# Expert stage of a four-layer fp32 kernel: who makes the masks, where fillers stand, how wide the first layer is

## The diff under test

VectorE now makes `pm` of all four blocks, each in one operation, directly behind the marking of that block, and a sum and reciprocal of each block by itself; the maxima of blocks 2 and 3 come in between. POOL keeps only the four diagonals. ScalarE's order of exponentials and copies is changed to suit. Ahead of the first turn one filler over 256 columns replaces two over 512; two fillers over 256 columns are new ahead of the first layer, and one ahead of the second. Each first-layer matmul runs over 64 columns, its own 32 and the 32 of its neighbour, whose results are not read.

```diff
-BUSY_EXPERTS = (2, 1, 1, 3)
+BUSY_EXPERTS = (1, 2, 1, 3)
 # POOL
-                def mark(j):
-                    pool.wait_ge(S("moe_rep"), j + 1)
-                    link(pool.tensor_scalar(rep[:, j, :], rep[:, j, :], LOWEST, None, ALU.is_equal))
-                    link(pool.tensor_tensor(pm[:, j, :], rep[:, j, :], ex[:, j, :], ALU.mult))
-                    pool.sem_inc(S("pm_a"), 1)
                 def diagonal(j):
-                    pool.wait_ge(S("moe_sum"), j // 2 + 1)
+                    pool.wait_ge(S("moe_sum"), j + 1)
...
-                mark(0)
-                diagonal(0)
-                mark(1)
-                for j in range(1, 4):
+                for j in range(4):
                     diagonal(j)
 # TensorE
-                keep_busy(BUSY_EXPERTS[0], 0)
+                keep_busy(BUSY_EXPERTS[0], 0, 2 * P)
...
-                    pe.wait_ge(S("pm_a" if j < 2 else "pm_b"), j % 2 + 1)
+                    pe.wait_ge(S("pm"), j + 1)
...
+                keep_busy(BUSY_EXPERTS[1], 3, 2 * P)
                 pe.wait_ge(S("pooled"), 2)
                 for e in range(E):
-                    last = full(bank[:, 2 + e % 2, e // 2 * B:(e // 2 + 1) * B], w1[half, e // 2, :],
-                                pool_[half, e // 2, :])
+                    last = full(bank[:, 2 + e % 2, e // 2 * 2 * B:(e // 2 + 1) * 2 * B], w1[half, e // 2, :],
+                                pool_[half, e // 2:e // 2 + 2, :])
                 last.then_inc(S("expert_ps"), 1)
+                keep_busy(BUSY_EXPERTS[2], 0, 2 * P)
 # ScalarE
             expert_exp(0)
+            expert_exp(1)
             expert_tokens(0)
-            expert_exp(1)
+            expert_exp(2)
             expert_tokens(1)
-            expert_exp(2)
+            expert_pmt(0)
             expert_exp(3)
+            expert_pmt(1)
             expert_tokens(2)
-            expert_pmt(0)
-            expert_pmt(1)
             expert_pmt(2)
 # VectorE
+                def expert_pick(j):
+                    dve.wait_ge(S("moe_rep"), j + 1)
+                    dve.scalar_tensor_tensor(out=pm[:, j, :], in0=rep[:, j, :], scalar=LOWEST, in1=ex[:, j, :],
+                                             op0=ALU.is_equal, op1=ALU.mult).then_inc(S("pm"), 1)
                 expert_max(0)
                 expert_max(1)
-                expert_max(2)
-                expert_mark(0)
-                expert_max(3)
-                expert_mark(1)
-                expert_sums(0)
-                expert_mark(2)
-                expert_mark(3)
-                expert_sums(1)
-                for j in (2, 3):
...
+                for j in range(4):
+                    expert_sum(j)
+                    expert_mark(j)
+                    if j < 2:
+                        expert_max(j + 2)
+                    expert_pick(j)
```

More of the change, by code:

```diff
@@ L484, in build @@
         pmt = cut(1024).rearrange("p (j h n) -> p j h n", j=4, h=2)
-        pool_ = cut(E // 2 * B).rearrange("p (e b) -> p e b", e=E // 2)
+        pool_ = cut((E // 2 + 1) * B).rearrange("p (e b) -> p e b", b=B)
         hid = cut(E * B).rearrange("p (two e b) -> p two e b", two=2, b=B)
@@ L550, in pooled_to @@
         def pooled_to(q, par):
-            return pool_[64 * par:64 * par + C, :, q:B:NQ].rearrange("p e g -> p g e")
+            return pool_[64 * par:64 * par + C, 0:E // 2, q:B:NQ].rearrange("p e g -> p g e")
         def pooled_of(q, par):
@@ L680, in experts @@
                     link(pool.memset(pool_[64 * par + C:64 * par + C + 1, :, :], 1.0))
-                def mark(j):
-                    pool.wait_ge(S("moe_rep"), j + 1)
-                    link(pool.tensor_scalar(rep[:, j, :], rep[:, j, :], LOWEST, None, ALU.is_equal))
-                    link(pool.tensor_tensor(pm[:, j, :], rep[:, j, :], ex[:, j, :], ALU.mult))
-                    pool.sem_inc(S("pm_a"), 1)
+                    link(pool.memset(pool_[64 * par:64 * par + C, E // 2, :], 0.0))
                 def diagonal(j):
-                    pool.wait_ge(S("moe_sum"), j // 2 + 1)
+                    pool.wait_ge(S("moe_sum"), j + 1)
                     link(pool.tensor_scalar(share_d[:, j, :], ident, mo[:, 8 + j:9 + j], None, ALU.mult))
                     pool.sem_inc(S("share_d"), 1)
-                mark(0)
-                diagonal(0)
-                mark(1)
-                for j in range(1, 4):
+                for j in range(4):
                     diagonal(j)
@@ L1539, in _ @@
             act.wait_ge(S("expert_ps"), HID_PS)
-            act.activation(hid.rearrange("p two e b -> p two (e b)"), bank[:, 2:4, 0:E // 2 * B], ACT.Gelu)\
+            act.activation(hid[:, :, :, :], bank[:, 2:4, :].rearrange("p two (e k b) -> p two e k b", k=2, b=B)[:, :, :, 0, :], ACT.Gelu)\
                 .then_inc(S("hid"), 1)
@@ L1940, in expert_mark, with expert_sum @@
                                       imm_value=LOWEST).then_inc(S("moe_rep"), 1)
[L1942 to L1945, removed]
+                def expert_sum(j):
+                    dve.wait_ge(S("moe_exp"), j + 1)
+                    dve.reciprocal(mo[:, 8 + j:9 + j], mo[:, 4 + j:5 + j]).then_inc(S("moe_sum"), 1)
+                def expert_pick(j):
+                    dve.wait_ge(S("moe_rep"), j + 1)
+                    dve.scalar_tensor_tensor(out=pm[:, j, :], in0=rep[:, j, :], scalar=LOWEST, in1=ex[:, j, :],
+                                             op0=ALU.is_equal, op1=ALU.mult).then_inc(S("pm"), 1)
                 expert_max(0)
                 expert_max(1)
-                expert_max(2)
-                expert_mark(0)
-                expert_max(3)
-                expert_mark(1)
-                expert_sums(0)
-                expert_mark(2)
-                expert_mark(3)
-                expert_sums(1)
-                for j in (2, 3):
-                    dve.wait_ge(S("moe_rep"), j + 1)
-                    dve.scalar_tensor_tensor(out=pm[:, j, :], in0=rep[:, j, :], scalar=LOWEST, in1=ex[:, j, :],
-                                             op0=ALU.is_equal, op1=ALU.mult).then_inc(S("pm_b"), 1)
+                for j in range(4):
[4 more added lines that the diff above has]
+                    expert_pick(j)
                 dve.wait_ge(S("xtok_ps"), 4)
```

## What the kernel has to compute

```python
def _L2_ffn_ref(x, gate_w, gate_b, weight1, weight2):      # 32 batch rows, 256 tokens, 32 channels
    logits = jnp.einsum('bsd,ed->bse', x, gate_w) + gate_b
    probs = jax.nn.softmax(logits, axis=1)                  # over the tokens
    vals, idx = jax.lax.top_k(probs.transpose(0, 2, 1), K)  # K = 8 tokens of each expert
    ...
    pooled = jnp.einsum('bked,bke->bed', gathered, topv)
    h = jax.nn.gelu(einsum([pooled, 1], weight1))           # 33 -> 128 of each expert
    out = einsum([h, 1], weight2)                           # 129 -> 32
    ...
    return outputs.at[batch, flat_idx].add(out * topv)
```

## Baseline

| what | value |
|---|---|
| median of three runs | 381.66 us (379.14 to 382.67) |
| the profiled execution | 379.56 us, span 377.7 us, mean granted clock 0.961 |
| share of the span that TensorE / VectorE / ScalarE / POOL were busy | 90% / 60% / 50% / 20% |
| granted TensorE clock in 40 slices | 9 or more of ten in all but four: one of 8, two of 5 (the 31st and 32nd), the last |
| expert stage, chain of waits: first logit matmul | starts at 273.86 us |
| ... first mask on POOL begins / block 1's turn on TensorE begins | 277.01 us / 282.66 us |
| ... pooled result complete | 291.77 us |
| ... Gelu begins | 297.22 us |
| ... second layer | 1.91 us from 297.87 us |
| ... fillers and products back, until VectorE's first addition to x | 4.51 us from 299.78 us |
| one diagonal on POOL | 608 ns |
| two filler matmuls over 512 columns at full clock (each runs as two passes) | 1.88 us |

### Profiler output for the unedited kernel

How to read it: one execution, slowest core, us unless ns; L and a number is a source line. 1 busy time by engine, 2 the same in 40 slices (tenths; PEclk the granted TensorE clock), 3 DMA queues, 4 the chain that set the end, 5 groups by cost and what they waited for, 6 DMA issues and landing times.

```text
span 377.7 us, 9524 instructions
## 1 busy us (share of the span) xinstructions
PE 340.7 (90%) x4050; PEld 228.1 (60%) x4050; DVE 225.6 (60%) x460; ACT 190.0 (50%) x415; POOL 74.9 (20%) x80
## 2 busy tenths in 40 slices
PE   8979999999998989889889897999979999999990
PEld 2445565656646888647554495377448754763790
DVE  5689767789848321358568746634351275245894
ACT  2897788988866300164836364702543215033560
POOL 4037778866610001000000000000060000000000
PEclk9999999999999999899999999999995599999996
DMA  9950000000070000020000000000000000000004
GB/s 251 121 176 3 2 3 2 3 3 2 3 154 16 3 3 3 4 56 2 2 2 0 1 2 3 0 2 2 0 0 2 0 3 0 2 2 1 2 0 114
DMA packets 7570, 8.95 MB, mean 24 GB/s; under 512 B 3856, under 2 KB 6816, under 8 KB 7200
## 3 DMA queue, kind: packets, MB, share of 16 engines
q1 hardware_dynamic: 5862, 7.28, 9.0%
q10 hardware_dynamic: 1664, 1.05, 0.9%
HBM read 5.70 MB, written 1.05 MB: 18 GB/s over the span
## 4 chain that ended last, share of the span: by engine, by line
PE 64%; DVE 16%; ACT 11%; issue 5%; POOL 1%; ACTq 0%; DVEq 0%; POOLq 0%
PE bank L709 28%; PE bank L1144 6%; PE bank L284 6%; PE bank L278 5%; PE bank L1071 4%; PE bank L1082 3%; PE bank L910 2%; ACT lnv L383 2%; PE bank L934 2%; PE bank L1205 2%; ACT rs L388 2%; DVE arena L1852 1%; DVE xn L370 1%; PE bank L823 1%; PE bank L811 1%
## 5 line engine op out<-in xcount | busy, mean ns | idle before, releaser
L377 ACT ACTIVATE sq<-bank 128x512 f32<-128x512 f32 x33 | 19.5, 593 | 62.2 <-PE bank L278 50.0
L709 PE MATMUL bank<-xn,sb_w_attn 128*128 128x512 f32 x64 | 34.5, 621 | 3.0 <-DVE attn_scratch L1613 1.8
L284 PE MATMUL bank<-sq,sb_consts 128*128 128x512 f32 x66 | 34.8, 611 | 0.6 <-ACT sq L377 0.3
L383 ACT ACTIVATE lnv<-bank 128x512 f32<-128x512 f32 x33 | 19.7, 597 | 30.3 <-PE bank L284 30.2
L629 POOL COPY arena<-arena 64x512 f32<-64x512 f32 (+1 forms) x32 | 32.9, 1105 | 5.4 <-ACT arena L1324 4.6
L709 PE MATMUL bank<-arena 64*32 64x256 f32 (+4 forms) x450 | 28.8, 403 | 4.1 <-POOLq L691 2.6
L709 PE MATMUL bank<-sb_consts 128*128 128x512 f32 (+2 forms) x76 | 32.3, 540 | 0.0
L709 PEld LDWEIGHTS bank<-arena 64*32 64x32 f32 (+3 forms) x450 | 19.1, 184 | 17.5 <-issue 5.8
L1144 PEld LDWEIGHTS bank<-arena,sb_w_late 128*128 128x128 f32 x180 | 23.0, 190 | 10.8 <-DVE arena L1910 8.0
L1144 PE MATMUL bank<-arena,sb_w_late 128*128 128x128 f32 (+1 forms) x180 | 26.4, 283 | 1.4 <-DVE arena L1910 0.3
L621 POOL TENSOR_TENSOR attn_scratch<-attn_scratch 128x512 f32<-128x512 f32 x16 | 20.4, 1275 | 33.0 <-DVE attn_scratch L1623 33.0
(11 more groups left out here) (214 smaller groups left out, 669.4 us busy)
## 6 DMA issues: line engine op xcount, KB each, us to landing
sb_w_late<-in_w_late SPq DMA_DIRECT2D x1, 1100.5 KB, 17.4
arena<-in_w_spec SPq DMA_DIRECT2D x4, 256.0 KB
arena<-arena SPq DMA_DIRECT2D x4, 256.0 KB, 4.4
arena<-fourier SPq DMA_DIRECT2D x1, 768.0 KB, 15.3
sb_w_attn<-in_w_attn SPq DMA_DIRECT2D x1, 641.0 KB, 5.2
xR<-in_x ACTq DMA_DIRECT2D x4, 128.0 KB, 3.2
xR<-in_x SPq DMA_DIRECT2D x4, 128.0 KB, 3.8
arena<-arena SPq DMA_DIRECT2D x4, 128.0 KB, 2.6
```

Source lines behind the costliest of these rows:

```text
L284: pe.matmul(bank[:, var_bank(i), :], mean32, sq[:, i % 2, :], start=True, stop=True)\
L377: act.activation(sq[:, i % 2, :], bank[:, centre_bank(i), :], ACT.Square).then_inc(S("ln_squared"), 1)
L383: act.activation(lnv[:, i % 2, :], bank[:, var_bank(i), :], ACT.Ln, bias=LN_EPS[norm_of(i)])\
L709: return mm(ps, lhsT, rhs, start=True, stop=True)
```

## On the chip

New time over old: 0.968, so faster.

The kernel with the change takes 368.35 us (median of four runs, 367.5 to 369.16). The kernel before, run beside it, took 380.4 us (378.38 to 382.67). The ratio is 0.968, with a 95% interval of 0.961 to 0.975: 12.05 us less. The later sets of runs have the kernel before at 378.9 to 379.1 us in the median and the change at 366.45 in one run, so by whole runs the gain is 10 to 12 us.

A forecast was written before the change was run, and what follows sets the result against it. The prediction took POOL's early masks and TensorE's fallen clock to bound the expert stage. Gains of 7.8, 1.3, 1.0 and 0.7 us sum to 10.8, so 381.7 becomes 371 us, range 368 to 376.

The forecast's parts named there:

- POOL's masks and the clock bound the stage: Expert stage: POOL's two-operation early masks delay block 1's turn to 282.66 us; TensorE's clock then falls from 1.00 to 0.50.
- VectorE's order sets the pace: After the change VectorE's own rows time the four masks; pooled result near 284.0 instead of 291.8 us, 7.8 us gained.
- The clock stays at 1.00: TensorE's turns and poolings lie almost back to back, so the clock likeliest holds; last 16 pooling passes take half of 3.31 us.
- the likeliest case: Expert stage: TensorE's clock stays at 1.00 after the change; 10.8 us gained, 381.7 becomes 371 us.
- Pooled result to Gelu: Stretch through the first layer: 5.4 us become about 4.1, despite new fillers outlasting the copies and 64 columns; 1.3 gained.
- The second layer halves: Second expert layer on TensorE: its 1.91 us halve, 1.0 us gained.
- The last 4.5 us: End of the expert stage, behind the second layer: partly VectorE's time, so only 0.7 us gained.
- The strongest way to slower: VectorE and POOL slow each other, clock falls, wide layer and fillers run at 0.50: near 384 us; chance of slower 0.02.

## Looking back

### Why the prediction was right, and what it had too small

The forecast was 371 us, 10.8 us gained in the expert stage (from the first logit matmul to VectorE's first addition to x), with 368 to 376 us as the range. Measured were 368.35 us, and 11.50 us gained in the stage. The main cause: TensorE no longer waits 2.3 us for POOL's second mask, so its clock does not fall from 2.4 to 1.2 GHz at 283 us and stay low for 20.5 us, and the chain of masks itself is 3.9 us shorter. The clock then has to stay up across the two layers as well, and the masks do not see to that: in the five traces with both the two fillers ahead of the first layer and its 64 columns it held, and in the other seven whose clock had held through the pooling (no filler there, only one, or 32 columns) it fell.

**POOL's masks and the clock bound the stage: right.** With VectorE making the masks, and nothing else changed, the kernel took 372.2 us and the stage 21.67 us instead of 30.43. With POOL's masks kept, but two fillers put where TensorE had waited for them, it took 374.43 us and the stage 24.42 us, the clock at 1.00 through the pooling. So the pause caused this fall, and POOL's masks cost 3.8 us besides: from the first logit matmul to the pooled result that kernel took 13.91 us and the change 10.07, both at a clock of 1.00. POOL needed 0.88 to 1.15 us for a comparison and 0.73 us for a product of 128x256, one behind the other; VectorE does both in one operation of 0.42 us. The Trainium skill (GPSIMD Engine Reference, section 4.1, Engine selection) puts elementwise work on VectorE and calls two-input operations on POOL about two times slower; 0.73 against 0.42 us, a factor of 1.7, roughly agrees. The Trainium skill (TensorE: Matmul & The Clock Gate, section "HAM oscillation — how this bites in real kernels") also tells of a matmul kernel that waits for data between short bursts and loses its clock; the fall behind the 2.3 us pause is of that kind, though the waits that it describes are longer.

**VectorE's order sets the pace: right only as far as block 1.** The masks were forecast at 277.7, 279.4, 280.5 and 281.6 us. They were done at 276.8, 278.2, 279.1 and 280.0 us; the stage began 0.6 us earlier in that trace, so the step was 0.3 to 1.0 us too slow. It did no harm, because from block 1's turn at 278.20 us TensorE's own products set the pace, without a gap in the profile, until the pooled result at 283.33. That is 10.07 us behind the first logit matmul, where 10.1 were forecast: 7.84 us gained against 7.8. With the mask of block 1 made half a microsecond earlier the stage gained only 0.13 us.

**The clock stays at 1.00 because the turns and poolings lie close together: right result, incomplete reason.** That holds as far as the pooling. With the masks alone, the clock fell in the first layer and stood at 0.50 for 6.8 us. With all fillers and only the width taken back to 32 columns it fell as well, in two traces of two, though TensorE was never idle around it, and the stage took 21.45 and 21.40 us instead of 18.93. The prediction had booked the 64 columns as a cost that eats part of the gain. They cost nothing: the layer's 32 passes took 2.0 us at 1.00 with 32 columns as with 64, and 3.6 and 3.7 us at 0.50. In the traces they are worth 2.5 us. So the likeliest case came true with the help of a part of the change that the forecast had on the wrong side; that much was luck.

**Pooled result to Gelu, 1.3 us: 1.44 measured.** The new fillers outlast the copies of the pooled result by 0.7 us, where half a microsecond was forecast; the first layer at 64 columns took 2.0 us.

**The second layer halves, 1.0 us: 0.7 measured.** 32 small passes went from 1.91 to 1.21 us, a factor of 1.6 for a clock of twice the speed.

**The last 4.5 us, 0.7 gained: this was the mis-sized term, 1.52 measured.** At 0.50 the three fillers, 2.93 us, ended at 302.57 us, about 1.0 us after VectorE had the first product's operand ready; the fillers had become the path. At 1.00 they take 1.56 us and hide behind VectorE's 1.8, and the eight product passes take 1.18 us.

**The strongest way to slower, VectorE and POOL slowing each other and the new work running at half clock, did not happen.** A diagonal on POOL took 606 ns beside busy VectorE, 608 before. But part of it was real: with the new fillers and the 64 columns alone, under the old masks, the kernel took 381.39 us, 0.9% more than before, for they then run at 1.2 GHz on the path.

Outside the stage nothing was won: 73.41 us from the first addition to x until the end, in both traces. The 0.6 us ahead of it is no effect of the change; that part ended between 271.2 and 276.2 us in the twelve other traces, of kernels that do not touch it.

Left open: what makes the clock fall in the first layer. It is not idle time: 0.70 us of it ahead of the second layer was borne, while the clock fell with none under 32 columns, and with none under 64 columns when one filler less stood ahead of the layer and none ahead of the first turn (stage 19.34 us). It may depend on more than the edits: that kernel and the one without the two fillers (19.55 us) have one trace each, and their stages began at 275.90 us or later, where no trace that kept its clock began behind 274.35. The narrow layer is surer, since its stage began at 274.22 us in one of its two. Open is also why some executions of the kernel before are 6 us shorter (372.9 us at a mean clock of 0.977). The filler ahead of the second layer was left out once, without effect (18.94 us); one trace can't show that it never helps.

### What to carry to other kernels

When the page shows the granted clock at 5 of ten in a slice, look ahead of it for the wait that TensorE had, and price the stage at both clocks: here 2.3 us of waiting cost about 6 us in the 20 us behind it. Parts of such a change are not additive. The fillers and the 64 columns alone lost 1.3 us and the masks alone won 8.8, but together they won 11.5; so keep fillers only where the clock is up to be held, and test each with traces of its stage, more than one where the clock is in question, since a whole run hides 2 us. And check what fillers do if the clock falls all the same, for at half speed they outlast the wait that they were to cover.

### What was not expected of the hardware

A TensorE that the profile shows as busy all the time can lose its clock. With the first layer as 32 passes of 33x32, fillers on both sides and 2.00 us of 2.00 busy, the granted clock went from 1.00 to 0.50 about 1.2 to 1.4 us into the layer, in both traces. With the same passes over 64 columns, half of them waste, and the same two fillers ahead, it stayed at 1.00 in five traces. The width alone does not secure it: with 64 columns, one filler ahead and a TensorE just as busy, it fell 1.9 us into the layer, in the one trace.

The waste costs nothing. At 1.00 the 32 passes took the same time over 32 columns (the kernel before with its pause filled) and over 64 (the change):

```profile
290.52 1.98 PE L709 MATMUL bank<-arena 33*128 33x32 f32 x32 [0.30 <-DVE arena L1974]
```
```profile
285.29 2.00 PE L701 MATMUL bank<-arena 33*128 33x64 f32 x32
```

The narrow ones took 2.4 and 2.5 us where the clock fell in them.
